# The mixtures' output projection in unsplit fp32, by halves of the batches

### What is the reference?

```python
x = silu(x_prev * conv_w[:, 0] + x * conv_w[:, 1])
q, k, v, g = silu(x @ Wq), x @ Wk, x @ Wv, x @ Wg        # 16 heads, rotary on q and k
...                                                    # routed causal linear attention -> o
o = (o - mean(o)) / sqrt(var(o) + EPS)                  # per head of 16 values
out = silu(g) * o
out = out @ Wout                                        # 256 x 256
```

### Which lines change?

The projection takes unsplit fp32 values and weights: one matmul instruction of the program for each (batch, half of the features) in place of three. The low part and its step are gone; the high copy becomes one fp32 copy into a tile Y of its own. Wout is no longer split (a piece of the split has 584 words per partition, not 712). Scaling, turning, copying and projecting go by halves of the batches: half 0 is batches 0 and 1, and bank 2 + half holds both halves of the features of its two batches. In the listed orders y_low is struck out and y_high is renamed y_kept at the same place.

```diff
-PIECE = MIX_WORDS // PIECES
+PIECE = KT * MIX_COLS // PIECES
...
+            m["Y"] = al("Y", [P, KT, SEQ])
...
 # TensorE, m_turn
-                    q.wait_ge(*y_made.after(w, c))
-                    for f in range(KT):
-                        kb = free_bank(step, w, c, f)
-                        for l in range(BATCH):
-                            last = e.transpose(bank[kb][:, l * P:(l + 1) * P], M["yy"][:, l, f * P:(f + 1) * P],
-                                               ident_f[:, :])
-                        last.then_inc(y_turned.next(w, c, f), 1)
+                    for half in range(2):
+                        q.wait_ge(*y_made.after(w, c, half))
+                        kb = free_bank(step, w, c, half)
+                        for f in range(KT):
+                            for a in range(2):
+                                last = e.transpose(bank[kb][:, (2 * f + a) * P:(2 * f + a + 1) * P],
+                                                   M["yy"][:, 2 * half + a, f * P:(f + 1) * P], ident_f[:, :])
+                        last.then_inc(y_turned.next(w, c, half), 1)
 # TensorE, m_out
-                    q.wait_ge(*y_low.after(w, c, 1))
                     for half in range(2):
+                        q.wait_ge(*y_kept.after(w, c, half))
...
-                                last = three_pass(bank[kb][:, a * DM:(a + 1) * DM], Y_hi[:, kt, cols],
-                                                  Y_lo[:, kt, cols], mix_out_w(OP_hi)[:, kt, :],
-                                                  mix_out_w(OP_lo)[:, kt, :], kt == 0, kt == KT - 1)
+                                last = e.matmul(bank[kb][:, a * DM:(a + 1) * DM], M["Y"][:, kt, cols],
+                                                mix_out_w(raw)[:, kt, :], start=(kt == 0), stop=(kt == KT - 1))
 # ScalarE
-                elif step == "m_y_high":
+                elif step == "m_y_kept":
...
-                            q.wait_ge(*m_out_made.after(w, c - 1, 1))
-                        q.wait_ge(*y_turned.after(w, c, f))
-                        copy(Y_hi[:, f, :], bank[kb][:, :]).then_inc(y_high.next(w, c, f), 1)
+                            q.wait_ge(*m_out_made.after(w, c - 1, half))
+                        q.wait_ge(*y_turned.after(w, c, half))
+                        copy(M["Y"][:, :, 2 * P * half:2 * P * half + 2 * P],
+                             bank[kb][:, :].rearrange("p (f n) -> p f n", f=KT)).then_inc(y_kept.next(w, c, half), 1)
 # VectorE
-                elif step == "m_y_low":
...
-                        remainder(Y_lo[:, f, :], bank[kb][:, :], Y_hi[:, f, :]).then_inc(y_low.next(w, c, f), 1)
 # GpSimd, m_scale
-                    yh = M["yy"][:, :, :].rearrange("p l (h d) -> p (l h) d", d=MIX_HDV)
...
+                    for half in range(2):
+                        rows = slice(2 * half, 2 * half + 2)
+                        yh = M["yy"][:, rows, :].rearrange("p l (h d) -> p (l h) d", d=MIX_HDV)
...
```

More of the change, by code:

```diff
@@ L404, in hybrid_program @@
         in_m2.close()
-        Y_hi, Y_lo = (t[:, MIX_WORDS:MIX_WORDS + KT * SEQ].rearrange("p (k n) -> p k n", k=KT)
-                      for t in (OP_hi, OP_lo))
         def of_op(a, z, pattern, **kw):
@@ L488, in hybrid_program @@
                                "m_dev_inverted", "m_y_made"))
-        y_turned, y_high, y_low, m_out_made, m_x_added = (
-            tally(n) for n in ("m_y_turned", "m_y_high", "m_y_low", "m_out_made", "m_x_added"))
+        y_turned, y_kept, m_out_made, m_x_added = (
+            tally(n) for n in ("m_y_turned", "m_y_kept", "m_out_made", "m_x_added"))
         absorbed, abs_kept, bw_high, bw_split, v_absorbed, n_high, n_low = (
@@ L690, in hybrid_program @@
             elif step == "m_scale":
-                y_made.expect(*k)
+                for half in range(2):
+                    y_made.expect(*k, half)
             elif step == "m_turn":
-                for f in range(KT):
-                    take((step, *k, f), 2 + f, y_low, *k, f)
-                    y_turned.expect(*k, f)
-            elif step == "m_y_high":
-                for f in range(KT):
-                    y_high.expect(*k, f)
-            elif step == "m_y_low":
-                for f in range(KT):
-                    y_low.expect(*k, f)
+                for half in range(2):
+                    take((step, *k, half), 2 + half, y_kept, *k, half)
+                    y_turned.expect(*k, half)
+            elif step == "m_y_kept":
+                for half in range(2):
+                    y_kept.expect(*k, half)
             elif step == "m_out":
@@ L1339, in _ @@
                     e.activation(M["dev"][:, :, :], M["var"][:, :, :], ACT.Sqrt).then_inc(dev_made.next(w, c), 1)
-                elif step == "m_y_high":
+                elif step == "m_y_kept":
                     w, c = k
-                    for f in range(KT):
-                        kb = bank_of[("m_turn", w, c, f)][0]
+                    for half in range(2):
+                        kb = bank_of[("m_turn", w, c, half)][0]
                         if c:
-                            q.wait_ge(*m_out_made.after(w, c - 1, 1))
-                        q.wait_ge(*y_turned.after(w, c, f))
-                        copy(Y_hi[:, f, :], bank[kb][:, :]).then_inc(y_high.next(w, c, f), 1)
+                            q.wait_ge(*m_out_made.after(w, c - 1, half))
+                        q.wait_ge(*y_turned.after(w, c, half))
+                        copy(M["Y"][:, :, 2 * P * half:2 * P * half + 2 * P],
+                             bank[kb][:, :].rearrange("p (f n) -> p f n", f=KT)).then_inc(y_kept.next(w, c, half), 1)
                 elif step == "b_weights":
@@ L1726, in _ @@
                     if c:
-                        q.wait_ge(*y_made.after(w, c - 1))
+                        q.wait_ge(*y_made.after(w, c - 1, 1))
                     q.wait_ge(*dev_made.after(w, c))
                     e.reciprocal(M["inv_dev"][:, :, :], M["dev"][:, :, :]).then_inc(dev_inverted.next(w, c), 1)
[L1730 to L1734, removed]
-                        remainder(Y_lo[:, f, :], bank[kb][:, :], Y_hi[:, f, :]).then_inc(y_low.next(w, c, f), 1)
                 elif step == "m_x":
@@ L1948, in _ @@
                     w, c = k
-                    yh = M["yy"][:, :, :].rearrange("p l (h d) -> p (l h) d", d=MIX_HDV)
                     q.wait_ge(*dev_inverted.after(w, c))
                     q.wait_ge(*gate_done.after(w, c))
[L1952 to L1955, removed]
+                    for half in range(2):
+                        rows = slice(2 * half, 2 * half + 2)
+                        yh = M["yy"][:, rows, :].rearrange("p l (h d) -> p (l h) d", d=MIX_HDV)
+                        e.tensor_tensor(yh, yh, M["inv_dev"][:, rows, :].rearrange("p l h -> p (l h)").unsqueeze(2)
+                                        .to_broadcast([P, 2 * MIX_H, MIX_HDV]), ALU.mult).then_inc(
+                                            y_made.next(w, c, half), 1)
+                    full_rows = y_made.after(w, c, 1)
                 elif step == "b_weights":
```

### What does the profiler show before the change?

One profiled execution on the slowest core, in us unless ns is written; L12 is line 12 of the kernel. 1 busy time (PEld: TensorE's weight loads), 2 busy tenths in 40 slices (PEclk: granted clock), 3 DMA queues, 4 the chain that ended last, 5 costly groups with the idle time before them and its releaser, 6 DMA issues.

```text
span 1325.3 us, 23574 instructions
## 1 busy us (share of the span) xinstructions
PE 1231.4 (93%) x8056; PEld 1087.8 (82%) x8056; DVE 942.3 (71%) x2868; ACT 866.3 (65%) x2461; POOL 626.6 (47%) x683
## 2 busy tenths in 40 slices
PE   5899999999999999999997966899999999998796
PEld 3789999999999999999886855688888888886795
DVE  5776666666666666666675786877887877884775
ACT  3666666666666666666566642778878878876651
POOL 1734425344253442532332542667767667784243
PEclk9999999999999999999999987899999999999997
DMA  4000000000000000010002121000000000000001
GB/s 145 1 32 1 33 1 1 33 1 33 1 1 33 1 33 1 1 33 1 1 1 68 41 80 56 19 1 20 1 19 1 1 19 2 1 1 0 1 17 48
DMA packets 18551, 26.11 MB, mean 20 GB/s; under 512 B 6272, under 2 KB 14336, under 8 KB 17536
## 3 DMA queue, kind: packets, MB, share of 16 engines
q1 hardware_dynamic: 18432, 24.60, 6.1%
HBM read 20.14 MB, written 2.10 MB: 17 GB/s over the span
## 4 chain that ended last, share of the span: by engine, by line
PE 81%; DVE 10%; ACT 7%; issue 2%; POOL 0%; DMA 0%; POOLq 0%; DVEq 0%; ACTq 0%
PE bank L883 20%; PE bank L885 19%; PE bank L884 19%; PE bank L899 10%; PE bank L1149 6%; ACT a_probs L1224 1%; DVE stats L1437 1%; PE bank L1111 1%; PE bank L1112 1%; PE bank L1123 1%; DVE OP_lo L1449 1%; PE bank L972 1%; PE bank L950 1%; DVE m_oo L1709 1%; PE bank L894 1%
## 5 line engine op out<-in xcount | busy, mean ns | idle before, releaser
L1877 POOL TENSOR_TENSOR a_probs<-a_probs,a_rinv 128x128 f32<-128x128 f32 (+3 forms) x256 | 184.3, 721 | 398.6 <-DVE a_rinv L1522 398.5
L1515 DVE CUSTOM_DVE_ANT_0 bank<-bank,mask 128x128 f32<-128x128 f32 (+3 forms) x512 | 249.3, 488 | 55.9 <-PE bank L885 52.9
L1224 ACT ACTIVATE a_probs<-bank,a_negmax 128x128 f32<-128x128 f32 (+3 forms) x256 | 135.1, 528 | 165.8 <-DVE a_negmax L1515 165.8
L1877 POOL TENSOR_TENSOR b_probs<-b_probs,b_rinv 128x256 f32<-128x256 f32 (+2 forms) x192 | 171.5, 906 | 95.1 <-DVE b_rinv L1522 88.8
L1224 ACT ACTIVATE b_probs<-bank,b_negmax 128x128 f32<-128x128 f32 (+3 forms) x256 | 136.3, 532 | 19.2 <-DVE b_negmax L1515 18.8
L1172 ACT ACTIVATE a_PTh<-bank 128x384 fp32r<-128x384 f32 (+2 forms) x256 | 105.1, 411 | 29.7 <-PE bank L899 29.4
L1449 DVE TENSOR_TENSOR a_PTl<-bank,a_PTh 128x384 fp32r<-128x384 f32 (+2 forms) x256 | 115.8, 453 | 9.0 <-ACT a_PTh L1172 0.5
L899 PE MATMUL bank<-ident_f,a_probs 128*128 128x128 f32 x640 | 111.8, 273 | 6.7 <-DVE a_PTl L1449 6.6
L1172 ACT ACTIVATE b_PT<-bank 128x128 f32<-128x128 f32 (+3 forms) x256 | 104.2, 438 | 18.0 <-PE bank L899 17.9
L883 PE MATMUL bank<-OP_hi,a_W_hi 128*128 128x512 f32 x256 | 108.6, 424 | 3.9 <-DVE a_Vl L1449 2.4
L885 PE MATMUL bank<-OP_hi,a_W_lo 128*128 128x512 f32 x256 | 102.7, 401 | 0.0
(11 more groups left out here) (193 smaller groups left out, 4055.7 us busy)
## 6 DMA issues: line engine op xcount, KB each, us to landing
raw<-wa SPq DMA_DIRECT2D x7, 1024.0 KB, 4.8
X<-x SPq DMA_DIRECT2D x4, 512.0 KB, 6.9
b_wo<-wout_b SPq DMA_DIRECT2D x4, 512.0 KB, 4.1
out<-X SPq DMA_DIRECT2D x16, 128.0 KB, 1.8
raw<-wa SPq DMA_DIRECT2D x4, 256.0 KB, 5.2
b_qbt<-wqb_t SPq DMA_DIRECT2D x8, 128.0 KB, 2.5
b_wqraw<-wqb_pe SPq DMA_DIRECT2D x8, 128.0 KB, 4.2
OP_hi<-OP_hi SPq DMA_DIRECT2D x8, 128.0 KB, 2.3
```

Of the source, the lines that this page charges most:

```text
L1224: e.activation(probs[:, n % 2, i, 0:cols], bank[kb][:, 0:cols], ACT.Exp, bias=negmax[:, n % 8, i:i + 1], scale=-1.0, accum_out=rowsum[:, n ...
L1515: e.tensor_tensor_reduce(s_ap, s_ap, mask[:, SEQ - cols:SEQ], (-SCALE_A, -SCALE_B)[w], 3.0e38, ALU.add, ALU.min, (a_negmax, b_negmax)[w][: ...
L1877: e.tensor_tensor(pr, pr, (a_rinv, b_rinv)[w][:, n % 8, i:i + 1].to_broadcast([P, cols]), ALU.mult).then_inc(normed[w].next(n, i), 1)
```

### How fast was the old version?

| what | value |
|---|---|
| median of three runs | 1326.68 us (1326.15 to 1327.74) |
| profiled execution | 1327.1 us, its span 1325.3 us |
| PE busy | 1231.4 us (93%) |
| DVE busy | 942.3 us (71%) |
| ACT busy | 866.3 us (65%) |
| POOL busy | 626.6 us (47%) |
| chain that ended last, by engine | PE 81%, DVE 10%, ACT 7%, issue 2% |
| one scaling of 128x1024 on GpSimd, second mixture | 1932 ns |
| one addition to X of 128x512 on VectorE, second mixture | 683 ns |

### Did it help?

Change in run time: -0.77%.

The changed kernel took 1317.07 us (median of 4 runs, 1315.83 to 1317.57), the kernel before in the same comparison 1327.21 us. The ratio is 0.9923, 95% interval 0.9906 to 0.9940: 10.1 us faster. The forecast was 1322.2 us.

What follows compares the result with a forecast made beforehand. No single engine limits the mixtures; a chain through VectorE, TensorE, GpSimd and ScalarE does, with VectorE in listed order. Gains of 1.8 us (first mixture) and 2.7 (second), together 4.5, gave 1322.2 us, range 1316.0 to 1328.0.

Steps and rivals of the forecast that it cites:

- The low part's durations as the saving: Both mixtures: sixteen VectorE subtractions go; on the chain, pairs cost 1.21 and 1.22 us (first), 2.5 and 1.29 (second).
- the last pair: Second mixture, directly before the last projection: the last two low-part subtractions cost VectorE 1.29 us.
- the pair's 1.21 us: First mixture, step 2: the pair of low-part subtractions stands on the chain with 1.21 us.
- TensorE's extra time: Projections of both mixtures: unsplit product 3.7 us per step against 2.9; 6.4 us more in all, doubled at low clock.
- The halves: Each mixture's end: scaling the second half hides turning and copying of the first, about 1 us.
- The rival that the prediction named: TensorE ends most waits, last two steps at low clock: 6.4 and 1.6 us more, about 1331 us; chance slower 0.14.

### Why the direction was right and the gain came out twice as large

The main cause is two savings of about equal size. One is a pair of waits around the low part, the subtraction on VectorE that made the second part of the split value: VectorE waited there for ScalarE's copy, and the projection waited for VectorE. The other is the work by halves of the batches. The unsplit product alone, with whole steps, took 1321.75 us against 1327.57 before: 5.8 us. The halves alone, with the split product, took 1321.86 us, a ratio of 0.9960: 5.3 us. Together they gave 10.1 us. Putting the two waits alone back into the changed kernel cost 4.9 us, putting VectorE's time alone back about 1 us.

**The low part's durations as the saving: not what paid most.** The prediction summed the subtractions that stood on the chain of waits, 1.2 to 1.3 us a pair and 2.5 us where VectorE also waited. When sixteen VectorE instructions of 672 ns were put back at their places, without waits, the kernel took 1318.02 us, within 1 us of the changed kernel's 1317.07. When instructions of 0.17 us were put there that wait for the copy and that the projection waits for, it took 1322.12 us. So the waits are worth about 4.9 us (ratio to the kernel before 0.9960 against 0.9923) and the time off the chain about 1 us. That run gives back both waits at once, VectorE's for the copy and the projection's for VectorE; how they share it was not separated.

Neither run has a subtraction of full length that the projection waits for, and at the end of the second mixture that length counted. From the last inverse deviation to the last addition to X the kernel with the halves and the split product needs 8.39 us (1309.33 to 1317.72), the changed kernel 6.91, and the changed kernel with the waits put back only 7.12 (1311.31 to 1318.43). From the start of the turning to the projection it is 2.13, 1.51 and 1.62 us. So of the 1.48 us between the first two ends about 0.5 is the subtraction's length; most of the rest is the projection, which ran at a lower clock beside the split product, as told below. The prediction's 1.29 us for the last pair comes near the 1.48 in part by luck.

**The step that was missed.** The prediction said that the low part stops what is listed behind it in VectorE. It did not ask what stood listed ahead of it. In step 2 of the first mixture, in the kernel before, the high copies were done at 798.6 us, VectorE was at the next step's sums until 800.45, and TensorE began the projection at 801.79 after 3.79 us of idling. In the changed kernel it began 1.83 us after the start of the turning (the transposes), where it had been 5.73. The product did this and not the halves: with the halves alone TensorE still idled 3.19 us at this place, with the unsplit product in whole steps 0.69. The prediction charged that place only the pair's 1.21 us. The Trainium skill, in "TensorE: Matmul & The Clock Gate", section "Architectural detail: the array is 16× 32×32, not 1× 128×128", says that VectorE's queue is strictly first in, first out. The trace agrees: the copy ended 1.8 us before the subtraction that needed it, and VectorE was at earlier entries all that time.

**TensorE's extra time: right at the full clock, too much otherwise.** The prediction put the unsplit projection at 3.7 us per step against 2.9, which makes 6.4 us in all at the full clock, and said that the difference doubles at the low clock, as in the last two steps; its sum then took 0.8 us a step without the doubling. Measured were 3.47 us at the full clock, 0.6 more than the split product. In step 2 of the two mixtures the unsplit projection took 4.87 and 5.12 us, partly at the low clock, where the split one had taken 4.4 and 5.3 (801.79 to 806.20, 1300.80 to 1306.08). The first mixture's last projection had been at the full clock in the kernel before as well, with passes 0.12 us apart. In the last step of the second mixture the unsplit projection even took less than the split one. Busy time by stretch there, kernel before (columns: stretch, its us, PE, PEld, DVE, ACT, POOL busy, granted clock, DMA share, GB/s):

```profile
1314.80:1317.50 2.70, 1.09 (x8) 0.85 (x8) 1.27 (x2) 1.09 (x2) 0.00 (x0) 0.92 0.00 0
1317.50:1320.40 2.90, 2.83 (x13) 2.83 (x14) 0.02 (x1) 0.00 (x0) 0.00 (x0) 0.50 0.00 0
1320.40:1322.00 1.60, 1.58 (x13) 1.38 (x12) 0.69 (x1) 0.00 (x0) 0.00 (x0) 0.97 0.00 0
```

and the changed kernel:

```profile
1306.20:1308.90 2.70, 1.35 (x9) 1.11 (x10) 0.00 (x0) 0.60 (x1) 1.95 (x2) 1.00 0.01 3
1308.90:1312.40 3.50, 3.42 (x16) 2.66 (x14) 0.73 (x2) 0.60 (x1) 0.00 (x0) 1.00 0.05 19
```

TensorE had worked 1.09 of the 2.70 us before the old projection, which then ran at 1.2 GHz (0.50) for 2.9 us; it took 4.4 us in all. It had worked 1.35 of the 2.70 us before the new one, which stayed at 2.4 GHz (1.00) and took 3.47 us. The halves are not what kept the clock up: with the halves and the split product the first 13 passes ran at 0.50 again, and with the unsplit product in whole steps the last projection ran at 1.00. No run held the clock fixed, so this share of the gain is read from the traces, not tested.

**The halves: a size that was too small.** The prediction gave them about 1 us at the end of each mixture, 2 in all, because scaling the second half hides turning and copying the first. Undoing them in the changed kernel cost 4.7 us (1321.75 against 1317.07). In the changed kernel the two ends gave 1.4 and 1.9 us. From the last inverse deviation to the last addition to X the second mixture needs 6.91 us in the changed kernel (1305.45 to 1312.36), and 8.27 with the halves undone:

```profile
1308.53 0.55 DVE L1723 RECIPROCAL m_inv_dev<-m_dev 128x64 f32<-128x64 f32 x1 [0.45 <-ACT m_dev L1333]
...
1316.80 0.69 DVE L1730 TENSOR_TENSOR X<-X,bank 128x512 f32<-128x512 f32 x1 [1.04 <-PE bank L1047]
```

From the first mixture's last inverse deviation to that of the next layer norm it is 10.14 us against 12.08 (802.28 to 812.42, 801.81 to 813.89). With the split product the halves gave 1.4 us at the second mixture's end and 0.8 at the first's. The rest lies in the second mixture's earlier steps, which the prediction gave nothing. From its inverse deviation of step 1 to that of step 3 the halves gave 0.9 us with the unsplit product and 1.25 with the split one; by what means is not shown. In step 0 the turning starts after a shorter idle. TensorE's timeline of the changed kernel:

```profile
1253.34 2.13 PE L1038 MATMUL bank<-ident_f,m_yy 128*128 128x128 f32 x8 [5.39 <-POOL m_yy L1945]
```

with the halves undone:

```profile
1254.80 1.97 PE L1036 MATMUL bank<-ident_f,m_yy 128*128 128x128 f32 x8 [6.26 <-POOL m_yy L1940]
```

and the stretch that follows, first the changed kernel, then with the halves undone:

```profile
1256.00:1260.00 4.00, 4.00 (x25) 4.00 (x24) 2.53 (x8) 3.61 (x6) 2.35 (x1) 0.95 0.01 2
```

```profile
1256.00:1260.00 4.00, 4.00 (x19) 3.98 (x18) 3.04 (x9) 2.18 (x4) 1.77 (x1) 0.55 0.01 4
```

TensorE idled 5.39 us rather than 6.26, and from 1256 to 1260 us it ran at 0.95 of the full clock rather than 0.55, in a part of the mixture where it is busy all the time. From the layer norm's inverse deviation to step 1's the changed kernel is 1.56 us shorter (58.43 against 59.99). But the halves need not be the cause. With VectorE's time alone put back, the halves are there and the idle is shorter still, and the clock was low:

```profile
1253.96 2.13 PE L1042 MATMUL bank<-ident_f,m_yy 128*128 128x128 f32 x8 [5.11 <-POOL m_yy L1958]
```

```profile
1256.00:1260.00 4.00, 4.00 (x17) 3.98 (x16) 3.72 (x11) 2.47 (x5) 1.74 (x2) 0.52 0.02 6
```

Of the 1.56 us that kernel had 0.54 (it needed 59.45). What the halves are worth in step 0 is therefore open.

**The rival that the prediction named**, that TensorE ends most waits and pays 6.4 us and more, did not come: in step 2 of the first mixture the projection left 3.9 us earlier after the turning began and took about 0.5 us more.

### What carries over to other kernels?

For a small instruction between two engines, look up both sides of its place in the in-order list: what it holds up behind it, and what it stands behind while its input is ready. Here the waits on both sides were worth about 4.9 us and sixteen instructions of 0.67 us, put back without waits, about 1 us; where the second wait was longest, TensorE idled 3.79 us for it. A dearer product on the busiest engine can pay if it takes an engine out of the relay (the chain of engines that hand a value on). Working such a relay by halves paid 0.8 to 1.9 us at each mixture's end and about 1 us in the middle of the second; what came of the clock differed from kernel to kernel.

### What did the runs show of the hardware?

A VectorE subtraction with both operands in SBUF took 682 ns at the least and up to 2855 ns when inserted beside GpSimd work, and even one of 128x1 up to 2325 ns. Reductions of 128x512, which read one operand, took 627 to 680 ns at the same places of the list. The Trainium skill, in "SBUF — State Buffer", section "Who interferes with whom", says that a VectorE instruction with two SBUF inputs contends with a GpSimd instruction that reads SBUF and that tensor_reduce does not; the runs agree. An unsplit fp32 product of 256 columns took two instructions and 0.43 us at the full clock (3.47 us for eight), against 0.12 us for one of the three passes of the split product.
